# Fetching 34 of 1564 edge columns row by row from SyncE and ScalarE instead of GpSimd, in a two-layer graph network

## The diff under test

The last column of 34 of the 391 groups is no longer gathered by GpSimd. Its 128 rows are fetched one by one by plain DMAs whose source row is held in a register: for 23 of the columns SyncE issues them, 8 rows in each pass of its loop over the groups; for 11 ScalarE does, 4 rows in each pass. A DMA brings the column's 128 node numbers into one partition first, and one register load then takes sixteen of them. The rows land in a double buffer of each queue's own, and TensorE transposes from there; a SyncE column is used 3 groups after the 16 groups in which it is fetched, a ScalarE column 5 groups after its 32. No such column is under way where the first list ends. The node tiles of `h` for the nodes' own product get one buffer instead of two, and the load of the next unit moves from the first to the third group of a unit.

```diff
+SIDE_LOAD = 16
+class SideRows:
+    def __init__(self, nc, ctx, semaphore, s, mem, name, every, lead, table, place_of, groups, gap=None):
+        self.nc, self.s, self.mem, self.every, self.table, self.place_of = nc, s, mem, every, table, place_of
+        period = P // SIDE_LOAD * every
+        self.starts, self.uses = [], {}
+        for start in range(0, groups, period):
+            use = start + period + lead
+            if use < groups and not (gap and start < gap[1] and use >= gap[0]):
+                self.uses[use] = len(self.starts)
+                self.starts.append(start)
+        self.rows = ctx.enter_context(nc.sbuf_tensor(f"side_{name}_rows", [P, 2, s.d], F32))
+        self.numbers = ctx.enter_context(nc.sbuf_tensor(f"side_{name}_numbers", [1, 2, P], I32))
...
+    def take_numbers(self, queue, i):
+        use = next(g for g, k in self.uses.items() if k == i)
+        n, c = self.place_of(use)
+        queue.dma_start(self.numbers[0:1, i % 2, :], self.mem.index[n][:, c + J - 1:c + J]
+                        ).then_inc(self.numbers_landed[i % 2], 16)
+    def fetch(self, queue, engine, g, until_used):
+        i = max(k for k, start in enumerate(self.starts) if start <= g)
+        after = g - self.starts[i]
+        if i + 1 < len(self.starts) and g == self.starts[i + 1] - 1:
+            self.take_numbers(queue, i + 1)
+        if after >= P // SIDE_LOAD * self.every:
+            return
+        if after == 0:
+            queue.wait_ge(self.numbers_landed[i % 2], (i // 2 + 1) * 16)
+            if i >= 2:
+                until_used(queue, next(u for u, k in self.uses.items() if k == i - 2))
+        first, part = after // self.every * SIDE_LOAD, after % self.every
+        if part == 0:
+            _, self.loaded = self.nc.values_load_multi_w_load_instructions(
+                self.numbers[0:1, i % 2, first:first + SIDE_LOAD], engines=(engine,), min_val=0,
+                max_val=self.s.nodes - 1,
...
+        for r in range(SIDE_LOAD * part // self.every, SIDE_LOAD * (part + 1) // self.every):
+            queue.dma_start(self.rows[first + r:first + r + 1, i % 2, :], self.table[bass.ds(self.loaded[r], 1), :]
+                            ).then_inc(self.landed[i % 2], 16)
+    def wait_landed(self, eng, g):
+        i = self.uses[g]
+        eng.wait_ge(self.landed[i % 2], (i // 2 + 1) * (16 * P))
+        return self.rows[:, i % 2, :]
...
-        node_h, node_hT = sb("node_h", [P, 2, 4, D]), sb("node_hT", [P, 4, P])
+        node_h, node_hT = sb("node_h", [P, 4, D]), sb("node_hT", [P, 4, P])
...
+        gap = (first.groups, first.groups)
+        by_sync = SideRows(nc, ctx, semaphore, s, mem, "sync0", 2, 3, mem.h_dram, place_of, s.groups, gap)
+        by_scalar = SideRows(nc, ctx, semaphore, s, mem, "scalar0", 4, 5, mem.h_dram, place_of, s.groups, gap)
+        sides = (by_sync, by_scalar)
...
-                for j in range(J):
+                for j in range(J - any(g in side.uses for side in sides)):
                     pool.indirect_dma_start(rows[:, ch, j, :], None, mem.h_dram,
...
-                pe.wait_ge(landed[ch], (g // CH + 1) * (16 * J))
+                pe.wait_ge(landed[ch], gathers_until(sides, g) * 16)
                 reach(pe, hT_ready[k], g // 2)
+                source = [rows[:, ch, j, :] for j in range(J)]
+                for side in sides:
+                    if g in side.uses:
+                        source[J - 1] = side.wait_landed(pe, g)
                 for j in range(J):
-                    t = pe.transpose(turned[k][:, j, :], rows[:, ch, j, :], mem.ident)
+                    t = pe.transpose(turned[k][:, j, :], source[j], mem.ident)
...
         def _(act):
+            by_scalar.take_numbers(act, 0)
             for g in range(s.groups):
...
+                if g == first.groups - 1:
+                    act.wait_ge(index_made, 1)
+                by_scalar.fetch(act, mybir.EngineType.Activation, g, until_turned)
...
-                reach(sp, nodes_turned, u - 1)
-                sp.dma_start(node_h[:, u % 2, 0:tiles],
+                reach(sp, nodes_turned, u)
+                sp.dma_start(node_h[:, 0:tiles],
...
             load_nodes(0)
+            by_sync.take_numbers(sp, 0)
             for g in range(s.groups):
                 ch, (edges, c) = g % CH, column_of(g)
+                if g == first.groups - 1:
+                    sp.wait_ge(index_made, 1)
+                by_sync.fetch(sp, mybir.EngineType.SP, g, until_turned)
                 sp.wait_ge(scanned, (g + 1) * J)
                 sp.dma_start(run_rows(mem.best_dram[edges.n][0:edges.rows, :], edges.columns)[:, c * H:(c + J) * H],
                              best[:, ch].rearrange("p j h -> p (j h)")).then_inc(stored[ch], 16)
-                for u, first_tile, tiles in unit_at(g, 0):
+                for u, first_tile, tiles in unit_at(g, 2):
                     if u + 1 < len(units):
                         load_nodes(u + 1)
```

More of the change, by code:

```diff
@@ L912, in gather_group @@
                                 ).then_inc(landed[ch], 16)
+SIDE_LOAD = 16
[11 more added lines that the diff above has]
+        self.numbers = ctx.enter_context(nc.sbuf_tensor(f"side_{name}_numbers", [1, 2, P], I32))
+        self.landed, self.numbers_landed = ([semaphore(f"side_{name}_{x}{k}") for k in range(2)]
+                                            for x in ("landed", "numbers_landed"))
+        self.loaded = None
+    def take_numbers(self, queue, i):
[19 more added lines that the diff above has]
+                max_val=self.s.nodes - 1,
+                skip_runtime_bounds_check_because="a node's number, which the reference itself indexes with")
+        for r in range(SIDE_LOAD * part // self.every, SIDE_LOAD * (part + 1) // self.every):
[5 more added lines that the diff above has]
+        return self.rows[:, i % 2, :]
@@ L917, with gathers_until @@
+def gathers_until(sides, g):
+    return sum(J - any(n in side.uses for side in sides) for n in range(g % CH, g + 1, CH))
 ROW_ROUNDS = 38
@@ L959, in sb, with column_of @@
             return ctx.enter_context(nc.sbuf_tensor("e0_" + name, shape, dt))
+        def column_of(g):
+            return (first, g * J) if g < first.groups else (second, (g - first.groups) * J)
         landed, h_turned, z_ready, stored = sems("landed"), sems("h_turned"), sems("z_ready", J), sems("stored")
@@ L972, in edges_of_layer0, with place_of @@
         best = sb("best", [P, CH, J, H])
+        def place_of(g):
+            edges, c = column_of(g)
+            return edges.n, c
+        gap = (first.groups, first.groups)
+        by_sync = SideRows(nc, ctx, semaphore, s, mem, "sync0", 2, 3, mem.h_dram, place_of, s.groups, gap)
+        by_scalar = SideRows(nc, ctx, semaphore, s, mem, "scalar0", 4, 5, mem.h_dram, place_of, s.groups, gap)
+        sides = (by_sync, by_scalar)
         turned = [ctx.enter_context(nc.psum_tensor(f"e0_turned{k}", [P, J, P], F32)) for k in range(2)]
@@ L994, in edges_of_layer0 @@
         sorted_beside = group_of_portion(s, 2 + SORT_PORTIONS)
-        def column_of(g):
-            return (first, g * J) if g < first.groups else (second, (g - first.groups) * J)
         @block.gpsimd
@@ L1074, in _, with until_turned @@
             dve.tensor_copy(mem.final[1][:], best[:, (s.groups - 1) % CH, J - 1, :])
+        def until_turned(eng, g):
+            eng.wait_ge(h_turned[g % CH], g // CH + 1)
         @block.tensor
@@ L1105, in _ @@
                     for t in range(tiles):
-                        mm = pe.transpose(search.bank[:, t * P:(t + 1) * P], node_h[:, u % 2, t, :], mem.ident)
+                        mm = pe.transpose(search.bank[:, t * P:(t + 1) * P], node_h[:, t, :], mem.ident)
                     mm.then_inc(nodes_turned, 1)
```

## The computation

```python
h = jnp.maximum(_layernorm(x, axis=-1), 0.0)
# layer 0, with h as input_matrix
neighbors = input_matrix[edge_trg]
neighbors_repr = jax.nn.relu(neighbors @ fc_w + fc_b)
agg = jax.ops.segment_max(neighbors_repr, edge_src, num_segments=n_nodes)
agg = jnp.maximum(agg, 0.0)
x = x + jnp.concatenate([input_matrix, agg], axis=1) @ weights_matrix
# layer 1 follows: messages of x[src] and edge_attr, segment mean, update, layer norm
```

## Baseline

| | before |
|---|---|
| median of 3 runs | 4665.4 us (4664.96 to 4669.58) |
| the profiled execution, timed | 4666.76 us |
| its span in the profile | 4665.0 us |
| PE busy | 3402.1 us (73%) |
| DVE busy | 2639.9 us (57%) |
| ACT busy | 1226.8 us (26%) |
| POOL busy | 3319.0 us (71%) |

### Profiler output for the unedited kernel

One profiled execution on the slowest core, in us unless ns is written; L12 is line 12 of the kernel. 1 busy time (PEld: TensorE's weight loads), 2 busy tenths in 40 slices (PEclk: granted clock), 3 DMA queues, 4 the chain that ended last, 5 costly groups with the idle time before them and its releaser, 6 DMA issues. The chain is left out here.

```text
span 4665.0 us, 59907 instructions
## 1 busy us (share of the span) xinstructions
PE 3402.1 (73%) x14248; PEld 2059.9 (44%) x14248; DVE 2639.9 (57%) x6097; ACT 1226.8 (26%) x3291; POOL 3319.0 (71%) x3465
## 2 busy tenths in 40 slices
PE   1288888888998999999676666666666666666644
PEld 0144444444444444444565444444444444444433
DVE  8788888787666666666564333333333333333337
ACT  7211111111222222222464222222222222222223
POOL 0277777777777777776675777777777777777765
PEclk9999999999999999999898888888888888888865
DMA  4177777776777777777685555555555555555533
GB/s 128 55 254 254 264 255 264 258 268 249 267 261 260 264 265 263 266 260 262 199 246 175 161 156 158 154 160 158 158 156 156 158 158 158 159 157 155 160 106 120
DMA packets 369286, 931.37 MB, mean 200 GB/s; under 512 B 82719, under 2 KB 148935, under 8 KB 319081
## 3 DMA queue, kind: packets, MB, share of 16 engines
q1 hardware_dynamic: 191032, 561.69, 33.1%
q0 software_dynamic: 119296, 264.20, 21.0%
q10 hardware_dynamic: 58800, 103.64, 6.6%
HBM read 389.92 MB, written 539.28 MB: 199 GB/s over the span
## 5 line engine op out<-in xcount | busy, mean ns | idle before, releaser
L1008 POOL DMA_INDIRECT e_rows<-h_dram,index x1564 | 1521.7, 973 | 666.9 <-issue 476.4
L911 POOL DMA_INDIRECT e_rows<-message_dram,e_staged x1564 | 1476.8, 944 | 505.0 <-issue 442.0
L1057 DVE SCALAR_TENSOR_TENSOR e_best<-e_best,mask,e_z 128x512 f32<-128x512 f32 x1564 | 1168.6, 747 | 518.1 <-PE e_z L1093 419.2
L1093 PE MATMUL e_z<-fc_w,e_hT 128*128 128x512 f32 x3128 | 1436.5, 601 | 0.2 <-DVE e_best L1057 0.2
L1318 PE MATMUL e_z<-e_rows,ident_wide 128*128 128x512 f32 x782 | 534.0, 771 | 522.5 <-DMA e_rows<-message_dram,e_staged 522.0
L1093 PEld LDWEIGHTS e_z<-fc_w,e_hT 128*128 128x128 f32 x3128 | 571.4, 194 | 558.1 <-issue 475.5
L1378 DVE SCALAR_TENSOR_TENSOR e_total<-e_total,mask,e_message 128x128 f32<-128x128 f32 x1564 | 542.3, 347 | 271.6 <-ACT e_message L1348 99.2
L1129 ACT COPY e_hT<-e_turned 128x512 f32<-128x512 f32 x391 | 228.9, 585 | 1669.3 <-PE e_turned L1085 1647.6
L904 DVE COPY e_staged<-index 128x4 int32 (+1 forms) x392 | 75.0, 192 | 985.6 <-PE e_z L1321 983.8
L1321 PEld LDWEIGHTS e_z<-wm_attr,e_attrT 128*128 128x128 f32 x3128 | 498.4, 227 | 251.2 <-issue 251.2
L1348 ACT ACTIVATE e_message<-e_z 128x512 f32<-128x512 f32 x391 | 227.6, 582 | 1060.5 <-PE e_z L1321 1058.6
(11 more groups left out here) (182 smaller groups left out, 2414.4 us busy)
## 6 DMA issues: line engine op xcount, KB each, us to landing
best_dram<-e_best SPq DMA_DIRECT2D x391, 1024.0 KB
result_dram<-e_total ACTq DMA_DIRECT2D x391, 256.0 KB
e_attr<-in_edge_attr_dram SPq DMA_DIRECT2D x391, 224.0 KB
e_rows<-h_dram,index POOLq DMA_INDIRECT x1564
e_rows<-message_dram,e_staged POOLq DMA_INDIRECT x1564
e_attr<-in_edge_attr_dram SPq DMA_DIRECT2D x391, 30.0 KB
h_dram<-h SPq DMA_DIRECT2D x14, 448.0 KB, 3.0
after_own<-own_dram SPq DMA_DIRECT2D x14, 448.0 KB
```

Source lines behind the costliest of these rows:

```text
L911: pool.indirect_dma_start(rows[:, ch, j, :], None, table, bass.IndirectOffsetOnAxis(staged[:, ch, j:j + 1], 0)).then_inc(landed[ch], 16)
L1008: pool.indirect_dma_start(rows[:, ch, j, :], None, mem.h_dram, bass.IndirectOffsetOnAxis(mem.index[edges.n][:, c + j:c + j + 1], 0)).then_ ...
L1057: dve.scalar_tensor_tensor(best[:, ch, j, :], state, mem.mask[edges.n][:, c + j:c + j + 1], z[j][:], ALU.add, ALU.max).then_inc(scanned, 1)
L1093: pe.matmul(z[j][:], hT[:, k, j, :], mem.fc_w[:], start=True, stop=True).then_inc(z_ready[j], 1)
```

## A guess before measuring

The prediction took GpSimd's gathers to bound the changed stage: 4665.4 us, less 43 us for 34 gathers, plus 4 us for TensorE's uneven work and late side columns, gives 4626 us, range 4616 to 4655 us.

## On the chip

The edit cost 4.7% of the run time.

The kernel became slower: 4887.07 us (median of 4 runs, 4883.54 to 4891.8) against 4665.18 us before, a ratio of 1.0474 with a 95% interval from 1.0461 to 1.0488. The forecast was 4626 us. Nearly all of the 222 us lie in the stage of layer 0: its last store goes out at 2432.2 us instead of 2212.9, 219 us later, and what follows takes about as long as before.

A forecast was written before the change was run, and what follows sets the result against it.

The forecast's parts named there:

- GpSimd bounds the stage before: In the changed stage, GpSimd's 1564 gathers, one every 1.28 us, set the pace; taking 34 away saves 43 us.
- TensorE can follow a stage that is 2.2% shorter: TensorE, busy 279.5 of 300 us where fullest, has an estimated 7% of room there and more elsewhere.
- the 4 us allowed for unevenness: In the changed stage, 4 us off the gain for TensorE's uneven small portions of work and side columns landing late.
- SyncE has time to spare: On SyncE's queue, eight row fetches at a store's 0.32 us each add 2.6 us of a group's 5.1 us.
- The strongest way to the other side: Over 0.6 us a row fills SyncE's 5.1 us; at 0.7 us, about 4960 us; slower overall had chance 0.10.
- ScalarE and the single node buffer cost nothing: ScalarE's fetches add 1.3 us of a group's 5.1 us; the single node buffer has four groups to fill, costing nothing.

## Looking back

### Why the prediction was wrong

The main cause of the loss is that SyncE's queue became the bound of the stage. Sixteen groups took 91.3 us on it (the mean of eight such periods in the second list), where GpSimd had needed 64 x 1.2775 = 81.8 us; 23 such periods at 9.5 us over are some 218 us, and 222 us were measured. The sum is an estimate: in the first list, where SyncE also loads the node tiles, most periods took 93 to 94.5 us, and around the end of that list, where nothing is fetched for 16 groups, 32 groups took 163.5 us, GpSimd's own pace. SyncE also issues the stores of the results, so a full queue holds up the buffers of VectorE, then TensorE, then GpSimd. With SyncE's register loads left out and every row DMA kept (all from the same sixteen source rows), the kernel took 4626 us instead of 4887. With four rows a pass instead of eight, and all of them right, it took 4640 us. The mean granted clock fell too, from 0.99 to 0.94 between 300 and 2150 us, but a stretch of 26 passes at 0.99 took 5.70 us a pass, as slow as the rest.

- *GpSimd bounds the stage before, at 1.28 us a gather, and 34 gathers off it are worth 43 us.* Right. With SyncE's queue relieved of its loads the kernel ran 42 us faster than before, and with 22 columns instead of 34 it ran 28.8 us faster (1.31 us each, within 20 to 35 us in all).
- *TensorE can follow a stage that is 2.2% shorter.* Right, as the run at 4626 us without SyncE's register loads shows; its gain lies between 34 and 49 us, so the 4 us allowed for unevenness can be neither confirmed nor denied.
- *SyncE has time to spare: eight rows cost 2.6 us more of a group's 5.1 us, at the 0.32 us of a store.* This is the step that failed, by a term left out of the sum and one that was too small. Eight rows took 3.14 us, and 4.12 us where they came right behind a store. The register load, which the sum left out, took 2.8 us for every sixteen rows, 1.4 us a pass. With a 0.35 us store and the gaps between instructions a pass came to 5.6 us in the pair looked at and to 5.7 us on the mean of 26. The price of the row alone, though low in the sum (0.32 us, where 0.39 to 0.52 were measured), would have fitted: without the loads a pass took 4.2 to 4.7 us, and the gain was there.
- *The strongest way to the other side: load and fetch over 0.6 us a row, then stores come late and VectorE waits for its buffer.* That is what happened. In a pair of passes of 11.15 us, less two stores of 0.35, sixteen rows take 0.65 us each, loads and gaps included. It had been given a chance of one in ten; a queue that the sum filled to more than half, with an unpriced load beside it, deserved more.
- *ScalarE and the single node buffer cost nothing.* Right once SyncE has room: with four rows a pass on SyncE the time fell by what the missing gathers are worth, both being in that kernel. In the changed kernel TensorE does wait 68.6 us for node tiles, whose loads stand in the same full queue; with four rows a pass, and also without SyncE's register loads, it never did. The buffer by itself was not measured.

The rows that land late, 170 us of waits at TensorE in the trace of the changed kernel, look like the cause and are for the most part a symptom. With five more groups between fetch and use these waits vanished, VectorE's wait for its stores rose from 373 to 609 us, and the time of the one run was only 27 us lower, about 9 of which belong to the column that this variant drops.

The DMA engines' share was 0.73 before between 300 and 2150 us and 0.66 after: they moved less in the same time, while SyncE's waits at its stores fell from 1866.8 to 122.9 us. The Trainium skill, Perfetto Trace Analysis, section "What 'DMA-bound' means", counts the sequencer that issues the DMAs, beside the DMA engines, among the things on which a kernel can be bound. The trace agrees, with one addition: of 148.1 us of SyncE's queue the row DMAs held 60.5 us and the register loads, which the trace lists apart from the DMAs, 36.2 us.

### What to carry to other kernels

When work is moved to a queue that looks idle, add up a whole pass of that queue, register loads included, and compare it with the pace of the bound; what the queue already issues (here the stores) is held up as soon as the sum is larger. The idle time of a queue is in its own waits: before the change 1866.8 us over 391 passes, 4.8 us a pass, and 8 rows (3.6 us on the mean of the two kinds) plus half a load (1.4 us) need 5.0. When several engines wait for different things after a change, look for the one queue that serves them all, and relieve it of one kind of instruction before lengthening leads.

### What the runs showed of the hardware

- A load of sixteen registers from SBUF took 1.18 us at best on SyncE, but a median of 2.8 us right behind a 1 MB store. Moved ahead of the store, its median was 1.23 us. The cost was moved only in part: the eight rows behind a store took 4.1 us instead of 3.14, the longest row DMA 1.14 us against a median of 0.23.
- In these traces the length goes with the time since the last store, and not with the queue. ScalarE issues no store in this stage, yet in the changed kernel its 17 register loads that began within 1.5 us after a store of SyncE's took a median of 2.88 us, and the 46 that began more than 3 us after one took 1.20 us. Row DMAs that began 1 to 2 us after a store took a median of 0.93 us on either queue, against 0.23 us on SyncE and 0.22 us on ScalarE more than 3 us after it. Why a store does this the traces do not show.
- The Trainium skill, Runtime: NRT & Kernel Launch, section "Instruction fetch mechanics", puts a register load at about 200 ns a register even in bulk. An estimate by that page would be 3.2 us for sixteen; the measured 1.18 us is 74 ns a register, and the median of 2.8 us right behind a store 176 ns. For this kernel the measurement decides.
- A DMA of one row of 512 B whose address comes from a register holds SyncE's queue for 0.39 us, register operation and gaps included; it moves 1/2000 of the bytes of the 1 MB store, which holds it for 0.35 us.
